# Attention with the keys on the partitions: scores computed transposed, softmax maximum spread by TensorE

**Profile.** How to read it: one execution, slowest core, us unless ns; L and a number is a source line. 1 busy time by engine, 2 the same in 40 slices (tenths; PEclk the granted TensorE clock), 3 DMA queues, 4 the chain that set the end, 5 groups by cost and what they waited for, 6 DMA issues and landing times. The chain is left out here.

```text
span 1917.6 us, 28251 instructions
## 1 busy us (share of the span) xinstructions
PE 1762.1 (92%) x8902; PEld 1185.5 (62%) x8902; DVE 1315.6 (69%) x2003; ACT 1036.7 (54%) x1811; POOL 828.2 (43%) x647
## 2 busy tenths in 40 slices
PE   2899999999998999999999999996999999999995
PEld 2466666556666646666655666754767667667663
DVE  6356666546666645666554666754998998999996
ACT  2235555324555423555533555634778777777775
POOL 0322322403231321332140322123988988988986
PEclk7999999999999999999999999997999999999998
DMA  8100010420001050000032000048102202202101
GB/s 297 72 17 18 12 28 6 127 67 17 17 12 28 16 173 12 23 12 24 11 104 72 1 1 1 1 127 328 45 17 71 87 16 71 87 11 77 44 11 55
DMA packets 74268, 106.40 MB, mean 55 GB/s; under 512 B 7458, under 2 KB 40746, under 8 KB 73258
## 3 DMA queue, kind: packets, MB, share of 16 engines
q1 hardware_dynamic: 74154, 104.95, 16.6%
HBM read 62.72 MB, written 42.21 MB: 55 GB/s over the span
## 5 line engine op out<-in xcount | busy, mean ns | idle before, releaser
L591 ACT ACTIVATE probs<-score_psum,neg_max 128x1024 f32<-128x1024 f32 x256 | 285.2, 1114 | 352.3 <-DVE neg_max L753 339.8
L1289 PE MATMUL ffn_psum<-x_parts,w 128*128 (+1 forms) x1408 | 360.4, 401 | 35.3 <-DMA x_parts<-x_parts_scratch 14.9
L753 DVE TENSOR_REDUCE neg_max<-score_psum 128x1 f32<-128x1024 f32 x256 | 312.4, 1220 | 34.1 <-PE score_psum L845 33.0
L1289 PEld LDWEIGHTS ffn_psum<-x_parts,w 128*128 128x128 f32 x1408 | 257.7, 189 | 124.3 <-DVE part L1230 25.7
L476 POOL TENSOR_TENSOR q_parts<-qk_full,q_parts 64x512 fp32r<-64x512 f32 x64 | 81.4, 1271 | 552.7 <-DVE q_parts L648 550.2
L1110 POOL TENSOR_TENSOR gate_up_sum<-part 128x512 f32<-128x512 f32 x176 | 269.5, 1533 | 94.0 <-DVE part L1230 93.2
L701 DVE COPY probsT<-transpose_psum 128x512 f32<-128x512 f32 x256 | 175.5, 685 | 182.8 <-PE transpose_psum L868 181.7
L868 PE MATMUL transpose_psum<-ident,probs 128*128 128x128 f32 x2048 | 267.3, 273 | 20.1 <-ACT probsT L551 18.2
L1230 DVE SCALAR_TENSOR_TENSOR part<-ffn_psum,consts,part 128x512 f32<-128x512 f32 x352 | 248.1, 741 | 53.1 <-PE ffn_psum L1289 26.1
L868 PEld LDWEIGHTS transpose_psum<-ident,probs 128*128 128x128 f32 x2048 | 234.6, 140 | 79.4 <-issue 56.4
L476 POOL TENSOR_TENSOR k_low<-qk_full,k_high 64x512 fp32r<-64x512 f32 x128 | 163.2, 1275 | 229.8 <-DVE k_high L648 222.3
(11 more groups left out here) (95 smaller groups left out, 2200.8 us busy)
## 6 DMA issues: line engine op xcount, KB each, us to landing
x_parts_scratch<-probs SPq DMA_DIRECT2D x64, 256.0 KB, 2.8
x_parts<-x_parts_scratch SPq DMA_DIRECT2D x7, 2048.0 KB, 7.8
x_in<-in_L_attn_x_dram SPq DMA_DIRECT2D x48, 256.0 KB, 2.6
ffn_values<-stage SPq DMA_DIRECT2D x33, 256.0 KB, 3.4
w<-ffn_values SPq DMA_DIRECT2D x11, 768.0 KB, 15.5
residual<-in_L_attn_x_dram SPq DMA_DIRECT2D x32, 256.0 KB, 2.8
x_scratch<-x_out SPq DMA_DIRECT2D x32, 256.0 KB, 2.1
residual<-x_scratch SPq DMA_DIRECT2D x8, 1024.0 KB, 5.3
```

The source lines that it names most:

```text
L591: nc.scalar.activation(probs[:, g % PROBS, :], score_psum[:, g % 2, :], ACT.Exp, bias=neg_max[:, g % PROBS, :], accum_out=sums[:, g // PV_ ...
L753: nc.vector.tensor_reduce(neg_max[:, g % PROBS, :], score_psum[:, g % 2, :], AX.X, ALU.max, negate=True).then_inc(max_ready, 1)
L1289: last = nc.tensor.matmul(psum[:, bank, :], w[:, i, which * KT + k, :], x_part(ph.chunk_of(use), part, k), start=part == 0, stop=part == 1)
```

**Starting point.**

- time, median of 3 runs: 1920.32 us (1919.71 to 1920.84)
- the profiled execution: its time, its span: 1919.4 us, 1917.6 us
- busy: TensorE, VectorE, ScalarE, GpSimd: 1762.1, 1315.6, 1036.7, 828.2 us
- mean granted TensorE clock: 0.981 of full speed
- one batch row of attention, 387 to 693 us of the span: 306 us: TensorE 292.7 busy, VectorE 182.9, ScalarE 139.8, GpSimd 76.5
- from 1305 us to the end (end of attention, feed-forward): 613 us: TensorE 546.1 busy, VectorE 542.9, ScalarE 452.6, GpSimd 510.9

**Reference program.**

```python
x = x + attn(layernorm(x))          # x: (4, 1024, 512)
x = x + ffn(layernorm(x))

def attn(x):
    q, k, v = x @ Wq + bq, x @ Wk + bk, x @ Wv + bv      # to 8 heads of 64
    scores = einsum('bdsh,bdth->bdst', q, k) / sqrt(8)
    weights = softmax(scores, axis=-1)                   # over the 1024 keys
    feats = einsum('bdst,bdth->bdsh', weights, v)
    return feats @ Wo + bo
```

**Patch.** The scores are computed transposed, with 128 keys on the partitions. A unit is now 128 keys, 512 queries and two heads; there are still 64 a row, eight to a block. The scores are plain fp32 matmuls that contract 64 rows each, head 0 in partitions 0 to 63 and head 1 in 64 to 127. ScalarE copies the scores to SBUF; VectorE keeps a running maximum of them over the eight key tiles; TensorE transposes this maximum, VectorE reduces it and negates it, and TensorE spreads it over the partitions into `max_psum`. VectorE adds it to the stored scores, ScalarE applies the exponential in place, GpSimd adds the eight tiles up, and TensorE multiplies this part sum by ones, which gives the sums over the keys on 64 partitions for each head. VectorE takes the reciprocal over 128x512 and multiplies the values product by it. The probabilities need no transposes, and q and k are not split any more. The rings, the filler schedule and the tail follow the new order, and the buffers for the residual, the normalised input and the output have four slots instead of two.

```diff
-UNITS = PAIRS * ST * 2
-PV_UNITS = 4
-LAG = 2
+HALVES = SEQ // NC
+BLOCKS = PAIRS * HALVES
+UNITS = BLOCKS * ST
...
+    tail = [("pv", BLOCKS - 2, 1), ("sum", BLOCKS - 2), ("spread", BLOCKS - 1)] + [("wo", i) for i in range(4)]
+    tail += [("pv", BLOCKS - 1, 0), ("pv", BLOCKS - 1, 1), ("sum", BLOCKS - 1), ("x1t", 0), ("x1t", 1)]
+    for i in range(2, ST):
+        if i + 2 < ST:
+            tail.append(("wo", i + 2))
         elif not last:
-            tail.append(("v", i - ST))
+            tail.append(("v", i + 2 - ST))
+        tail.append(("x1t", i))
...
-        probs = late("probs", [P, PROBS, SEQ])
-        probsT = late("probsT", [P, 2, ST, 2, PV_TOKENS])
+        probs = late("probs", [P, 2, ST, 2, NC])
+        run_max = late("run_max", [P, 2, NC])
...
-        score_psum = ctx.enter_context(nc.psum_tensor("score_psum", [P, 2, SEQ], f32))
-        transpose_psum = ctx.enter_context(nc.psum_tensor("transpose_psum", [P, 2, NC], f32))
+        score_psum = ctx.enter_context(nc.psum_tensor("score_psum", [P, 2, 2, NC], f32))
+        max_psum = ctx.enter_context(nc.psum_tensor("max_psum", [P, 2, NC], f32))
...
+            def part_sums(c, b, steps=range(1, ST)):          # GpSimd
+                for t in steps:
+                    pool.wait_ge(exp_done, b * UNITS + (c * ST + t + 1))
...
+                        nc.gpsimd.tensor_tensor(part_sum[:], part_sum[:], probs[:, c % 2, t], ALU.add
+                                                ).then_inc(part_sum_step, 1)
...
+            def copy_scores(g, b):                            # ScalarE
...
+                nc.scalar.activation(probs[:, c % 2, t], score_psum[:, g % 2], ACT.Copy).then_inc(raw_done, 1)
+
+            def exponentials(c, t, b):
+                act.wait_ge(add_done, b * UNITS + (c * ST + t + 1))
+                nc.scalar.activation(probs[:, c % 2, t], probs[:, c % 2, t], ACT.Exp).then_inc(exp_done, 1)
...
+                for g in range(0, UNITS, 2):                  # ScalarE's program
+                    copy_scores(g, b)
+                    copy_scores(g + 1, b)
...
+                    if g >= ST:
+                        for t in (g % ST, g % ST + 1):
+                            exponentials(g // ST - 1, t, b)
...
+            def running_max(g, b):                            # VectorE
+                c, t = g // ST, g % ST
+
+                dve.wait_ge(raw_done, b * UNITS + (2 + g + 1))
...
+                nc.vector.tensor_tensor(run_max[:], score_psum[:, g % 2], before, ALU.max).then_inc(max_done, 1)
+
+            def negative_max(c, b):
+                dve.wait_ge(max_transposed, b * BLOCKS + (1 + c + 1))
+                nc.vector.tensor_reduce(neg_max[:], max_psum[:].rearrange("p h (j t) -> p (h j) t", t=P), AX.X, ALU.max,
+                                        negate=True).then_inc(neg_max_ready, 1)
+
+            def subtract_max(c, t, b):
...
+                nc.vector.tensor_tensor(probs[:, c % 2, t], probs[:, c % 2, t], max_psum[:], ALU.add
+                                        ).then_inc(add_done, 1)
...
+                if kind == "sum":
...
+                    nc.vector.reciprocal(recip[:], general_psum[:, bank, :]).then_inc(emptied[bank], 1)
...
+                    nc.vector.tensor_tensor(featsT[:, p, tok], general_psum[:, values, :], recip[:],
+                                            ALU.mult).then_inc(emptied[values], 1)
...
+                for g in range(0, UNITS, 2):                  # VectorE's program
+                    c, t = g // ST, g % ST
+                    if t:
+                        running_max(g, b)
+                    running_max(g + 1, b)
+                    if c:
+                        subtract_max(c - 1, t, b)
+                        subtract_max(c - 1, t + 1, b)
+                    if t == ST - 2:
+                        negative_max(c, b)
...
+                    _, c, half = use                          # TensorE, kind "pv"
+                    for t in range(half * ST // 2, (half + 1) * ST // 2):
+                        pe.wait_ge(exp_done, b * UNITS + (c * ST + t + 1))
+                        for h in range(2):
+                            last = nc.tensor.matmul(out_bank[h * HD:(h + 1) * HD, :],
+                                                    v[:, t, p * P + h * HD:p * P + (h + 1) * HD],
+                                                    probs[:, c % 2, t, h, :], start=t == 0, stop=t == ST - 1)
...
+                    for h in range(2):                        # kind "sum"
+                        last = nc.tensor.matmul(out_bank[h * HD:(h + 1) * HD, :], ones[:], part_sum[:, h, :],
+                                                start=True, stop=True)
...
+            def scores(g, b):
...
+                pe.wait_ge(raw_done, b * UNITS + (2 + g - 2 + 1))
+                pe.wait_ge(max_done, b * (BLOCKS * MAXES) + (1 + (maxes(g - 2) if g >= 2 else 0)))
+                for h in range(2):
+                    rows = slice(h * HD, (h + 1) * HD)
+                    nc.tensor.matmul(score_psum[:, g % 2, h, :], kT[rows, p % 2, t * P:(t + 1) * P],
+                                     qT[rows, p % 2, tok], start=True, stop=True).then_inc(scores_done, 1)
+
+            def transpose_max(c, b):
...
+                        last = nc.tensor.transpose(max_psum[:, h, j * P:(j + 1) * P],
+                                                   run_max[:, h, j * P:(j + 1) * P], ident[:])
+
+            def spread_max(c, b):
...
+                        last = nc.tensor.matmul(max_psum[:, h, j * P:(j + 1) * P],
+                                                neg_max[:, n:n + 1].to_broadcast([P, P]), ident[:], start=True,
+                                                stop=True)
```

More of the change, by code:

```diff
@@ L55, in attention_schedule @@
     for i in range(EARLY_V, ST):
[L56 to L64, removed]
+        filler[V_UNITS[i - EARLY_V]].append(("v", i))
+    for c in range(BLOCKS - 2):
+        filler[ST * (c + 2)] += [("pv", c, 1), ("sum", c)]
     if not last:
         for i in range(ST):
[L67 to L75, removed]
+            filler[XT_UNITS[i]].append(("xt", i))
+    for p in range(PAIRS - 1 if last else PAIRS):
+        for n, g in enumerate(QK_UNITS[p]):
+            filler[g].append(("qk", (p + 1) % PAIRS, n))
+    for c in range(BLOCKS - 1):
+        filler[ST * (c + 1) + ST - 1].append(("pv", c, 0))
+    tail = [("pv", BLOCKS - 2, 1), ("sum", BLOCKS - 2), ("spread", BLOCKS - 1)] + [("wo", i) for i in range(4)]
[3 more added lines that the diff above has]
+            tail.append(("wo", i + 2))
         elif not last:
-            tail.append(("v", i - ST))
-        if i >= 2:
-            tail.append(("x1t", i - 2))
+            tail.append(("v", i + 2 - ST))
+        tail.append(("x1t", i))
     return filler, tail
@@ L274, in build_attention, with ring_uses @@
     schedule, last_schedule = attention_schedule(False), attention_schedule(True)
-    PER_PAIR = UNITS // PAIRS
-    PV_CHUNKS = UNITS // PV_UNITS
-    PV_TOKENS = PV_UNITS // 2 * P
+    IN_RING = ("xt", "qk", "v", "pv", "sum", "wo")
+    def ring_uses(filler, tail):
+        uses = [u for g in range(UNITS) for u in filler[g]] + list(tail)
+        return [u for u in uses if u[0] in IN_RING and u[0::2] != ("pv", 1)]
     first = Ring([("xt", i) for i in range(ST)] + [("qk", 0, n) for n in range(4)]
                  + [("v", i) for i in range(EARLY_V)], 2)
-    body, last_row = (Ring([u for g in range(UNITS) for u in filler[g]] + [u for u in tail if u[0] != "x1t"], 2)
-                      for filler, tail in (schedule, last_schedule))
+    body, last_row = (Ring(ring_uses(*s), 2) for s in (schedule, last_schedule))
     assert first.total % 2 == 0 and body.total % 2 == 0
-    qk_order = {u: n for n, u in enumerate(u for g in range(UNITS) for u in schedule[0][g] if u[0] == "qk")}
-    PROBS = 4
+    order = {ring: {u: n for n, u in enumerate(u for u in ring.number if u[0] != "pv")}
+             for ring in (first, body, last_row)}
     ctx = ExitStack()
@@ L304, in build_attention @@
         shift = sb("shift", [P, ST])
-        xn = sb("xn", [P, 2, F])
+        XN = 4
+        xn = sb("xn", [P, XN, F])
         xnT = sb("xnT", [P, KT, SEQ])
-        qk_full = sb("qk_full", [P, 2, NC])
-        q_parts, k_high, k_low = ([sb(name + "0", [P, 2, SEQ], f32r), late_parts[n]]
-                                  for n, name in enumerate(("q_parts", "k_high", "k_low")))
+        qT, kT = sb("qT", [P, 2, SEQ]), sb("kT", [P, 2, SEQ])
         v = sb("v", [P, ST, F])
[L312 to L318, removed]
+        neg_max = sb("neg_max", [P, 2 * CT])
+        part_sum = sb("part_sum", [P, 2, NC])
+        ones = sb("ones", [P, HD])
+        recip = sb("recip", [P, NC])
+        residual = sb("residual", [P, XN, F])
+        x1_out = sb("x1_out", [P, XN, F])
         x1_stats = sb("x1_stats", [P, 2, 6])
@@ L376, in done @@
             if b is None:
-                return first.number[use] + 1
```

(165 more changed lines are left out.)

275 lines of the change are left out of this document (118 added, 157 removed).

**Predicted.** TensorE (about 265 us a row) and VectorE (near 235), coupled, were to bound attention: 35 first block, 27 each later block, 60 tail make 284 us instead of 306; four rows save about 85, giving 1838 us, range 1770 to 1930.

**Effect.** Run time went up by 10.5%.

The changed kernel takes 2122.4 us (median of 4 runs, 2120.63 to 2123.18), against 1920.01 us for the kernel before in the same job: the ratio is 1.1052, with a 95% interval of 1.1033 to 1.1072, so the change costs 202 us. The kernel before ran its profiled execution in a span of 1917.6 us, the changed one in 2120.4.

The account below looks back on a forecast made before the run.

Parts of the forecast that it names:

- What is removed: TensorE, per batch row: old scores 65 us, transposes 51 and spreading of the reciprocals 7 go, 123 us in all.
- the 284 us forecast for a row after the change: Attention row: 35 us first block, 27 each later block, 60 tail; 284 us instead of 306.
- 265 us a row: TensorE's work in an attention row after the change, claimed to be about 265 us.
- 55 for scores: TensorE: 128 fp32 score matmuls cost 55 us a row if the array's row halves overlap as column halves do.
- 22 for maxima: TensorE: transposing and spreading the maximum adds about 22 us a row.
- 7 for sums: TensorE: the product with ones adds about 7 us a row.
- the way to slower that the forecast named: Heads' score matmuls run serially: TensorE 320 us work, some 15 gaps a row, kernel about 2035 us; slower overall 0.21.
- near 235 us a row for VectorE: VectorE's work per row: 146 us for two passes over 128x1024 per unit, plus about 90 for the rest.
- 150 were given: GpSimd: 56 additions a row at twice 1.27 us, or more beside a busy VectorE, about 150 us.
- TensorE and VectorE are both nearly full and coupled through two score buffers; I take 27 us for each later block: Attention blocks after a row's first: both engines nearly full, coupled through two score buffers, 27 us a block.
- about 90 us for reciprocals, values, normalisation and statistics together: VectorE, per row: one sum of about 90 us for these operations, beside 146 us of wide passes.
- The tail, forecast at 60 us: End of each row: 60 us, as the last block's subtraction, exponential and seven additions are no longer hidden.

**Why the prediction was wrong.**

The changed kernel was forecast to take 1838 us, 82 less than before; it took 2122.4 us, 202 more.

**The main cause.** VectorE's and ScalarE's queues form a loop: two running maxima, two subtractions, two exponentials, two copies of scores, with each engine waiting for the other. It turns in 7.45 us, where TensorE needs about 5.5, although neither engine has more than 5 us of its own work in a turn (a pair of units, each 128 keys by 512 queries of two heads). Putting the two subtractions ahead of the two maxima, with nothing else changed, brought the kernel from 2122.4 to 2001.7 us: 121 us come from the order alone. That kernel is still 82 us slower than the one before the change. The 128x512 reciprocal is the second cause. It takes 3.36 us and delays the multiplication that empties the PSUM bank which TensorE needs next; replaced by a copy it gave 64 us alone and 106 us once the order was mended. With both, and so without a true reciprocal, the kernel took 1895.7 us, 1.2% less than before the change. A gap of TensorE can cost more than its length, since the clock granted behind it can be the lower level for a while: in the kernel with the order mended, 13 of the 19 projections of q and k behind a gap of 2.3 us took 5.3 to 5.4 us instead of 3.7; in the changed kernel 4 of 19 did.

Point by point:

- **What is removed was priced rightly, but a row was not one length.** The forecast took 306 us for a batch row, a third of the time from 387 to 1305 us. From first scores to first scores the first three rows take 314.3, 313.8 and 310.2 us, and the last, which prepares no next row, 279.7. The mean, 304.5, is near 306, but the 284 us forecast for a row after the change were added up for one that prepares the next. For three rows this left out about 20 us of gain that the forecast's own terms promised. The last row, of which the forecast said nothing apart, lost most: 75 us, with TensorE idle for 75 us of it.
- **TensorE's work after the change: right in size, partly by luck.** The forecast said 265 us a row, but its terms give less: 293 busy, less 123, plus 55 for scores, 22 for maxima and 7 for sums are 254. The 11 us between have no term. Counted by starts at full clock the work is 268: scores 32 x 1.92, values 16 x 3.5, projections 32 x 3.5, transposed and spread maxima 8 x 2.96, sums 8 x 0.96, transposes 16 x 0.45. The terms fell short because a whole row before the change has 301 us busy, not 293, and scores cost 61 us, not 55. The score matmuls of the two heads do overlap, four in 1.9 us; the way to slower that the forecast named, heads one after the other, did not happen.
- **VectorE's and GpSimd's work: a little too high.** The forecast said near 235 us a row for VectorE, its busy time is 219 (passes of 1.22 us as forecast). GpSimd's additions cost 132 us (56 x 2.36) where 150 were given.
- **The step that failed: "TensorE and VectorE are both nearly full and coupled through two score buffers; I take 27 us for each later block".** A block is eight units, and a row has one first and seven later ones. The forecast took a block to be little more than the work of its fullest engine. It measured 34.3 us, with 28 of them busy. The coupling was named but not followed through the queues: which operation stands behind which one on its engine, and what that one waits for. A turn of the loop could have been added up from the diff and single durations. The order alone gives 4.3 us a block (34.3 to 30.0), and leaving out the reciprocal another 2.3 (30.0 to 27.7, 193.9 / 7). In 28 blocks the 7.3 us above the forecast come to 204 of the 284 us between forecast and measurement.
- **The reciprocal was given a place but no price and no wait.** It stood in about 90 us for reciprocals, values, normalisation and statistics together. It is 3.36 us, 4.9 times a 128x512 multiplication (0.69). The page "VectorE: DVE Perf Modes" of the Trainium skill, in its section on the fixed hardware budget, says that the divide runs on two slices with a repeat count of 8. The trace bears out that the operation is several times slower than a multiplication of the same shape, but the factor is 4.9 and not 8.
- **The tail, forecast at 60 us, measured 79.4,** which is 78 us in four rows. Its waits are those of a serial chain: the last block's subtractions, exponentials and additions feed the last product. GpSimd's small operations for the layer norm queue between its additions, and ScalarE's exponentials stood behind normalisations that wait for them. Letting ScalarE run the exponentials first gave 19 us in the kernel with the order mended; cutting six of seven additions of each block to 32 columns in all gave 48 us with the order mended and the reciprocal left out, most of it in the tail (8.6 of 14.8 us in the second row).
- **The clock was left out.** TensorE's granted clock over the row fell from 0.99 to 0.93. The row's 268 us of work at 2.4 GHz showed as 296 us busy; some of these 28 us may be modelled ends of matmuls, the rest is the lower level behind gaps. In the last row the granted clock was 0.88.
- **What is left.** With the order mended, the reciprocal left out and six of seven additions of each block cut to 32 columns, the kernel took 1847.3 us, 9 above the forecast. That is no proof that the rest was priced rightly, since this kernel leaves work out.

**What to carry to other kernels.**

When a change moves work from a full engine to three others, add up the turn of the loop between their queues, not only each engine's sum: start at one operation, and at each step take what it waits for or what stands ahead of it in its queue. If two engines hand tiles back and forth, let each run first what the other is waiting for; here a swap of two pairs of operations was worth 121 us. Check the last turn of an outer loop apart: it has less work to fill its waits with, and here it lost 75 us where the others lost 41 to 46. And allow more than its length for a gap of TensorE, because the clock behind it can be part of its price.

**What the runs showed of the hardware.**

A gap as short as 2.3 us can be followed by half clock, but need not be. In the kernel with the subtractions ahead of the maxima the granted clock was 0.67 in the 5.2 us behind one such gap, and a projection of 3.70 us took 5.40; so it was behind 13 of 19 gaps of this length, against 4 of 19 in the changed kernel. No run shows what decides between them. In the changed kernel a gap of 5 us was followed by 1.8 us at 0.50, that is 1.2 GHz, and 3.5 us at 0.52:

```profile
498.40:500.20 1.80, 1.80 (x8) 1.51 (x8) 0.00 (x0) 0.92 (x1) 1.80 (x1) 0.50 0.00 0
500.30:503.80 3.50, 3.50 (x9) 1.13 (x8) 2.01 (x3) 1.02 (x1) 3.42 (x3) 0.52 0.16 34
```

GpSimd adds two 128x1024 fp32 tiles in 2.36 us while VectorE reads one operand from PSUM and one from SBUF; its 128x512 additions take 1.26 us here, and 1.53 us in the feed-forward stage. VectorE's passes showed no sign of GpSimd: the subtraction took 1.21 us on average with GpSimd's additions of 2.36 us running beside it, and 1.21 us as well with most of these additions cut to 0.25 us.
